# A slot table from one-hot matmuls, routing for all tokens at once, and two jobs moved to other engines, in a transformer layer with a mixture of experts

**Trace summary.** The page is one execution under the profiler, slowest core; times in us unless marked ns, Lnnn a source line. Parts: engine busy times, 40 slices in busy tenths (PEclk is TensorE's granted clock), DMA queues, the critical chain, the costliest instruction groups (busy, mean ns, idle before and its releaser), DMA issues. The chain is left out here.

```text
span 493.9 us, 9913 instructions
## 1 busy us (share of the span) xinstructions
PE 365.9 (74%) x3586; PEld 261.2 (53%) x3586; DVE 270.8 (55%) x630; ACT 218.5 (44%) x368; POOL 253.0 (51%) x303
## 2 busy tenths in 40 slices
PE   2996799999999999767443400899996899998000
PEld 0563254455455455346432400899996799997000
DVE  2633756787787787138997570334433234332394
ACT  2642056777777777923332400233332133333145
POOL 3000055666666676712677864566665366664050
PEclk9999559999999999998785555799999799999655
DMA  8799504545646543352463200223322123321815
GB/s 279 249 336 266 124 27 111 166 130 133 168 129 142 160 132 88 99 158 85 129 107 82 69 0 23 76 86 98 97 88 86 44 86 98 96 78 54 281 70 170
DMA packets 47729, 60.51 MB, mean 123 GB/s; under 512 B 6138, under 2 KB 37258, under 8 KB 47690
## 3 DMA queue, kind: packets, MB, share of 16 engines
q1 hardware_dynamic: 42122, 47.58, 33.5%
q0 software_dynamic: 5568, 12.37, 8.6%
HBM read 40.80 MB, written 18.90 MB: 121 GB/s over the span
## 5 line engine op out<-in xcount | busy, mean ns | idle before, releaser
L708 DVE TENSOR_REDUCE m<-ps 128x1 f32<-128x512 f32 (+3 forms) x176 | 102.8, 634 | 44.8 <-PE ps L985 44.7
L461 POOL TENSOR_SCALAR_AFFINE_SELECT w<-w 128x256 f32<-128x256 f32 x64 | 26.0, 406 | 101.8 <-ACT w L581 101.8
L1167 PE MATMUL ps<-w,wqkv 128*128 x564 | 70.5, 276 | 5.5 <-issue 5.4
L581 ACT ACTIVATE w<-ps 128x1024 f32<-128x1024 f32 (+1 forms) x64 | 58.5, 916 | 35.6 <-PE ps L1003 35.6
L883 DVE TENSOR_TENSOR wqkv<-wqkv 128x512 bf16<-128x512 f32 x47 | 32.5, 692 | 74.3 <-ACT wqkv L631 74.3
L1154 PE MATMUL ps<-hold_q,w 128*128 128x128 bf16 x1128 | 72.7, 222 | 0.1
L982 PE MATMUL ps<-w,hold_q 66*128 66x512 bf16 (+3 forms) x256 | 65.9, 328 | 7.7 <-DMA hold_q<-maskb 4.7
L1154 PEld LDWEIGHTS ps<-hold_q,w 128*128 x1128 | 67.0, 100 | 0.4 <-DVE hold_q L879 0.4
L511 POOL DMA_INDIRECT hold_v<-x_scr,gidx x47 | 45.1, 960 | 41.6 <-PE ps L1142 36.2
L631 ACT ACTIVATE wqkv<-ps 128x512 f32<-128x512 f32 x47 | 28.1, 598 | 82.7 <-PE ps L1154 82.7
L1167 PEld LDWEIGHTS ps<-w,wqkv 128*128 128x128 bf16 x564 | 53.7, 99 | 11.8 <-issue 5.6
(11 more groups left out here) (143 smaller groups left out, 500.9 us busy)
## 6 DMA issues: line engine op xcount, KB each, us to landing
hold_w<-W_dram SPq DMA_DIRECT2D x32, 512.0 KB, 5.1
q_scr<-w SPq DMA_DIRECT2D x16, 256.0 KB, 3.1
k_scr<-w SPq DMA_DIRECT2D x16, 256.0 KB, 3.3
hold_q<-q_scr SPq DMA_DIRECT2D x16, 256.0 KB, 3.8
w<-k_scr SPq DMA_DIRECT2D x16, 256.0 KB, 4.6
w<-y_scr SPq DMA_DIRECT2D x4, 1024.0 KB, 9.1
ax<-xT_dram SPq DMA_DIRECT2D x4, 512.0 KB, 7.5
x_scr<-hold_q SPq DMA_DIRECT2D x4, 512.0 KB, 5.0
```

What stands on the lines that cost most here:

```text
L581: act.activation(dst, src, ACT.Exp, scale=1.0 / HD ** 0.5).then_inc(exp_done, 1)
L708: dve.tensor_reduce(m8[:, g % 2, heads[0]:heads[-1] + 1, i], bank, X, ALU.max).then_inc(bank_free, 1)
L1167: ins = pe.matmul(ps[:, 4 + k, 0:H], h[:, k, c * P:(c + 1) * P], blocks[c, r], start=(n == 0), stop=(n == len(terms) - 1))
```

**Starting point.**

| what | value |
| --- | --- |
| time, median of 3 | 496.68 us |
| profiled execution: its time, its span | 496.33 us, 493.9 us |
| TensorE (PE), matmuls | 365.9 us busy, 74% |
| VectorE (DVE) | 270.8 us busy, 55% |
| ScalarE (ACT) | 218.5 us busy, 44% |
| GpSimd (POOL) | 253.0 us busy, 51% |
| scatters into the slot table, L489 | 32, 35.8 us of GpSimd |
| token gathers, L511 | 47, 45.1 us of GpSimd |

**Reference program.**

```python
def _layernorm(x, axis=-1, eps=1e-05):
    m = jnp.mean(x, axis=axis, keepdims=True)
    v = jnp.var(x, axis=axis, keepdims=True)
    return (x - m) / jnp.sqrt(v + eps)
...
# attention: 16 heads of 16, causal softmax, x is [4, 512, 256]
        qkv = jnp.einsum('bsh,oh->bso', hidden_states, w_qkv)
...
        attn = jnp.einsum('bhqk,bhkd->bhqd', probs, v)
...
        return jnp.einsum('bsh,oh->bso', attn, w_o)
...
# experts: 16, two per token, 256 -> 512 -> 256
            logits = x @ router_w
            top_vals, top_ids = jax.lax.top_k(logits, TOP_K)
            probs = jax.nn.softmax(top_vals, axis=-1)
            combine = jnp.zeros((T, NUM_EXPERTS), dtype=x.dtype)
            combine = combine.at[jnp.arange(T)[:, None], top_ids].add(probs)
            out = jnp.zeros_like(x)
            for e in range(NUM_EXPERTS):
                h = jax.nn.silu(x @ W1[e]) @ W2[e]
                out = out + combine[:, e:e + 1] * h
...
    x = _layernorm(x + _L0_attn_ref(x, L0_attn_w_qkv, L0_attn_w_o), axis=-1)
    x = _layernorm(x + _L0_ffn_ref(x, L0_ffn_router_w, L0_ffn_W1, L0_ffn_W2), axis=-1)
```

**Modification.** GpSimd no longer scatters token numbers. For each of the 32 columns of token places, VectorE writes a 128x128 one-hot of the place in a tile and a 128x48 one-hot of the tile, times the token number (in two parts, the second of which is missing for the first two columns), and TensorE adds their products into one PSUM table of 128 slots by 48 tiles. Token counts of all sequences are gathered in one PSUM bank by extra matmuls, so the positions are worked out once, for all 2048 tokens, behind the loop; so are the gates. The routing keeps per sequence the two best experts and their one-hots. ScalarE normalises x1 with a scale and a shift, which GpSimd now makes in four small operations, and the residual has two buffers by turns. All eight late low parts of W2 are made by GpSimd, where it made four and VectorE four. The expert number of a tile comes from a compare with the running tile count and a transpose.

```diff
     def norm_factor(b):
-        pool.wait_ge(var_rdy, b + 1)
...
+        s = b % 2
+        pool.wait_ge(ln_step, 2 * QT * (b + 1))
+        pool.tensor_scalar(ve[:, s, :], mv[:, s, :, 1], EPS, None, ALU.add).then_inc(rstd_step, 1)
+        pool.tensor_scalar(shift[:, s, :], mv[:, s, :, 0], -1.0, None, ALU.mult).then_inc(rstd_step, 1)
+        pool.wait_ge(rstd_step, 3 * b + 1)
+        pool.tensor_tensor(rstd[:, s, :], ve[:, s, :], mhalf[:, :], ALU.pow).then_inc(rstd_step, 1)
+        pool.wait_ge(rstd_step, 3 * b + 3)
+        pool.tensor_tensor(shift[:, s, :], shift[:, s, :], rstd[:, s, :], ALU.mult).then_inc(rstd_rdy, 1)
     norm_factor(0)
     for b in range(B):
         if b + 1 < B:
             norm_factor(b + 1)
         late_low(2 * b)
-        place_tokens(b)
...
+        late_low(2 * b + 1)
     pool.wait_ge(gidx_rdy, 1)
...
     for b in range(B):
-        act.wait_ge(x1_rdy, QT * (b + 1))
+        s, tiles = b % 2, slice(QT * b, QT * (b + 1))
+        act.wait_ge(rstd_rdy, b + 1)
+        for i in range(QT):
+            ins = act.activation(x1[:, QT * b + i, :], r1[s][:, i, :], ACT.Identity, scale=rstd[:, s, i:i + 1],
+                                 bias=shift[:, s, i:i + 1])
+        ins.then_inc(x1_rdy, 1)
         if b > 0:
             act.wait_ge(x1_out, 16 * b)
-        act.copy(x1hl[:, :, 0:H], x1[:, QT * b:QT * (b + 1), :]).then_inc(x1_hi, 1)
+        act.wait_ge(x1_rdy, b + 1)
+        act.copy(x1hl[:, :, 0:H], x1[:, tiles, :]).then_inc(x1_hi, 1)
         for c in range(KC):
             act.wait_ge(x1T_rdy, KC * b + c + 1)
             act.copy(x1T[:, c, :], ps[:, 4 + c, :]).then_inc(x1T_cp, 1)
         if b + 2 < B:
             attention_high(b + 2)
-        act.wait_ge(gexp_in, b + 1)
-        act.activation(gtmp[:, 1, :], gtmp[:, 0, :], ACT.Exp).then_inc(gexp, 1)
         for n in (2 * b, 2 * b + 1):
             act.wait_ge(wch_in[n % W_SLOTS], 16 * (TURNS + n // W_SLOTS + 1))
             act.wait_ge(pv_done, QT * GROUPS)
             _, stage, (high, _) = w2_views(E // 2 + n, n % W_SLOTS)
             act.copy(high, stage).then_inc(wch_hi, 1)
+    act.wait_ge(gexp_in, B)
+    act.activation(gtmp[:, 1, :], gtmp[:, 0, :], ACT.Exp).then_inc(gexp, 1)
...
     def residual(b):
-        dve.wait_ge(ld_x1[b % 2], 16 * (b // 2 + 1))
+        s = b % 2
+        dve.wait_ge(ld_x1[s], 16 * (b // 2 + 1))
+        if b >= 2:
+            dve.wait_ge(x1_rdy, b - 1)
         for g in range(2):
             dve.wait_ge(op_rdy, 2 * b + g + 1)
-            dve.tensor_tensor(r1[:, 2 * g:2 * g + 2, :], ps[:, 2 + g, :].rearrange("p (i n) -> p i n", i=2),
-                              xres[b % 2][:, 2 * g:2 * g + 2, :], ALU.add).then_inc(res_done, 1)
+            dve.tensor_tensor(r1[s][:, 2 * g:2 * g + 2, :], ps[:, 2 + g, :].rearrange("p (i n) -> p i n", i=2),
+                              xres[s][:, 2 * g:2 * g + 2, :], ALU.add).then_inc(res_done, 1)
         for i in range(QT):
             if i % 2 == 0:
                 dve.wait_ge(res_done, 2 * b + i // 2 + 1)
-            dve.bn_stats(st[:, i, :], r1[:, i, :]).then_inc(ln_step, 1)
+            dve.bn_stats(st[:, i, :], r1[s][:, i, :]).then_inc(ln_step, 1)
         for i in range(QT):
             dve.wait_ge(ln_step, 2 * QT * b + i + 1)
-            dve.bn_aggr(mv[:, i, :], st[:, i, :]).then_inc(ln_step, 1)
...
+            dve.bn_aggr(mv[:, s, i, :], st[:, i, :]).then_inc(ln_step, 1)
+    def route(b):
+        tiles = slice(QT * b, QT * (b + 1))
+        dve.wait_ge(lg_rdy, b + 1)
+        lg = ps[:, 6, b * QT * E:(b + 1) * QT * E].rearrange("p (i e) -> p i e", e=E)
+        for i in range(QT):
+            ins = dve.max(top[:, i, :], lg[:, i, :])
+        chain(ins)
+        dve.tensor_tensor(gtmp[:, 0, tiles], top[:, :, 1], top[:, :, 0], ALU.subtract).then_inc(gexp_in, 1)
+        for i in range(QT):
+            ins = dve.max_index(topi[:, i, :], top[:, i, :], lg[:, i, :])
+        chain(ins)
+        chain(dve.tensor_tensor(hot[:, tiles, :, :], e_f[:, :].unsqueeze(1).unsqueeze(1).to_broadcast([P, QT, TOPK, E]),
+                                topi[:, :, 0:TOPK].unsqueeze(3).to_broadcast([P, QT, TOPK, E]), ALU.is_equal))
+        dve.tensor_tensor(anyb[:, tiles, :], hot[:, tiles, 0, :], hot[:, tiles, 1, :], ALU.add).then_inc(any_rdy, 1)
     attention_low(0)
     residual(0)
     attention_low(1)
     for b in range(B):
-        tiles = slice(QT * b, QT * (b + 1))
-        dve.wait_ge(rstd_rdy, b + 1)
-        for i in range(QT):
-            dve.tensor_scalar(x1[:, QT * b + i, :], r1[:, i, :], mv[:, i, 0:1], rstd[:, i:i + 1],
-                              ALU.subtract, ALU.mult).then_inc(x1_rdy, 1)
         if b + 1 < B:
-            dve.wait_ge(x1_rdy, QT * (b + 1))
             residual(b + 1)
         dve.wait_ge(x1_hi, b + 1)
-        dve.tensor_tensor(x1hl[:, :, H:2 * H], x1[:, tiles, :], x1hl[:, :, 0:H], ALU.subtract).then_inc(x1_lo, 1)
+        dve.tensor_tensor(x1hl[:, :, H:2 * H], x1[:, QT * b:QT * (b + 1), :], x1hl[:, :, 0:H],
+                          ALU.subtract).then_inc(x1_lo, 1)
         if b + 2 < B:
             attention_low(b + 2)
...
+        route(b)
...
-    step(dve.tensor_reduce(nt[:, :], cmp, X, ALU.add))
+    dve.wait_ge(pre_rdy, 1)
+    step(dve.tensor_scalar(cnt[:, 0, :], ps[:, 7, TT * E:(TT + 1) * E], float(P - 1), None, ALU.add))
+    step(dve.tensor_scalar(cnt[:, 1, :], cnt[:, 0, :], 7, None, ALU.logical_shift_right))
+    step(dve.tensor_copy(nt[:, :], cnt[:, 1, :]))
     step(dve.tensor_tensor_scan(binc[:, :], ones_f[:, :], nt[:, :], 0.0, ALU.mult, ALU.add))
...
+    dve.tensor_scalar(lep[:, :], binc[:, :], pcol[:, 0:1], None, ALU.is_le).then_inc(plan, 1)
+    dve.tensor_tensor(first[:, :], binc[:, :], nt[:, :], ALU.subtract).then_inc(plan, 1)
+    kk[0] += 2
+    dve.wait_ge(plan, kk[0])
+    dve.tensor_reduce(colf[:, 0:1], lep[:, :], X, ALU.add).then_inc(expert_of, 1)
+    step(dve.scalar_tensor_tensor(pos[:, :, :], first[:, :].unsqueeze(1).to_broadcast([P, TT, E]), float(P),
+                                  ps[:, 7, 0:TT * E].rearrange("p (t e) -> p t e", e=E), ALU.mult, ALU.add))
+    step(dve.tensor_tensor(prod[:, :, :, :], hot[:, :, :, :],
+                           pos[:, :, :].unsqueeze(2).to_broadcast([P, TT, TOPK, E]), ALU.mult))
+    step(dve.tensor_reduce(posf[:, :, :], prod[:, :, :, :], X, ALU.add))
+    step(dve.tensor_copy(posu[:, 0, :, :], posf[:, :, :]))
+    step(dve.tensor_scalar(posu[:, 1, :, :], posu[:, 0, :, :], 7, None, ALU.logical_shift_right))
+    step(dve.tensor_copy(hi_f[:, :, :], posu[:, 1, :, :]))
+    step(dve.scalar_tensor_tensor(lo_f[:, :, :], hi_f[:, :, :], -float(P), posf[:, :, :], ALU.mult, ALU.add))
+    for t in range(TT):
+        for k in range(TOPK):
+            n = TOPK * t + k
+            dve.tensor_scalar(place[:, n, :], iota_b[:, :], lo_f[:, t, k:k + 1], None, ALU.is_equal)
+            ins = dve.tensor_scalar(tile_of[:, n, 0, :], iota_b[:, 0:J], hi_f[:, t, k:k + 1], tok_f[:, k:k + 1],
+                                    ALU.is_equal, ALU.mult)
+            if t > 0:
+                ins = dve.tensor_scalar(tile_of[:, n, 1, :], iota_b[:, 0:J], hi_f[:, t, k:k + 1], float(TOPK * P * t),
+                                        ALU.is_equal, ALU.mult)
+            ins.then_inc(pair_rdy, 1)
+    table = ps[:, 7, TABLE:TABLE + J]
+    dve.wait_ge(table_rdy, 1)
+    step(dve.tensor_scalar(ei_tmp[:, :], table, -1.0, 0.0, ALU.add, ALU.max))
     dve.tensor_scalar(gidx[:, :], ei_tmp[:, :], 1, None, ALU.logical_shift_right).then_inc(gidx_rdy, 1)
-    step(dve.scalar_tensor_tensor(ef[:, :], ps[:, 7, 0:J], float(TOPK * T), spare[:, :], ALU.is_ge, ALU.mult))
-    dve.tensor_tensor(yidx[:, :], ef[:, :], ps[:, 7, 0:J], ALU.add).then_inc(yidx_rdy, 1)
+    dve.wait_ge(expert_at, 1)
+    dve.tensor_scalar(ei[0:1, 2:], ps[0:1, 6, TABLE:TABLE + J], float(E - 1), None, ALU.min).then_inc(ei_rdy, 1)
+    step(dve.scalar_tensor_tensor(ef[:, :], table, 0.0, spare[:, :], ALU.is_equal, ALU.mult))
+    dve.scalar_tensor_tensor(yidx[:, :], table, -1.0, ef[:, :], ALU.add, ALU.add).then_inc(yidx_rdy, 1)
+    dve.wait_ge(gexp, 1)
+    dve.tensor_scalar(gtmp[:, 0, :], gtmp[:, 1, :], 1.0, None, ALU.add).then_inc(gate_step, 1)
+    dve.wait_ge(gate_step, 1)
+    dve.reciprocal(gate[:, :, 0], gtmp[:, 0, :]).then_inc(gate_step, 1)
+    dve.wait_ge(gate_step, 2)
+    dve.tensor_tensor(gate[:, :, 1], gate[:, :, 0], gtmp[:, 1, :], ALU.mult).then_inc(gate_step, 1)
...
+    def counts(b):
+        pe.wait_ge(any_rdy, b + 1)
+        pe.matmul(ps[:, 7, b * QT * E:(b + 1) * QT * E], before[:, :],
+                  anyb[:, QT * b:QT * (b + 1), :].rearrange("p i e -> p (i e)"),
+                  start=(b == 0), stop=False, skip_group_check=True)
+        for t in range(QT * b, QT * (b + 1)):
+            ins = pe.matmul(ps[:, 7, (t + 1) * E:(TT + 1) * E].rearrange("p (t e) -> p t e", e=E), onesb[:, :],
+                            anyb[:, t, :].unsqueeze(1).to_broadcast([P, TT - t, E]),
```

(133 more changed lines are left out.)

88 lines of the change are left out of this document (22 added, 66 removed).

**After the run.** The kernel now needs 3.5% less time.

The changed kernel took 479.78 us (median of four, 478.64 to 480.20), against 497.12 us for the kernel before beside it: a ratio of 0.9648, with a 95% interval of 0.9622 to 0.9673. The forecast was 474 us with a range of 465 to 484 us. The spans of the two profiled executions are 493.9 us and 477.4 us.

The account below looks back on a forecast made before the run. It took VectorE's ordered list and hand-overs, not TensorE, as the bound where the change acts: 496.7 - 17 (loop) - 6 (tail) + 0.7 (expert numbers) = 474.4 us; predicted 474 us, range 465 to 484.

Parts of the forecast that it names:

- The loop: Loop over sequences, normalising x1 and routing: three periods were to save 5.8 us each, 17 us in all.
- a period of 10.5 us: Loop, per sequence: 8.5 us of VectorE work left, counted as 10.5 us with x1's new path, instead of 16.28 us.
- The tail: Behind the loop, up to the finished slot table: 15 us instead of 21.0 us, 6 us saved.
- the 94 one-hot instructions: Tail, VectorE's one-hots for the slot table: 0.10 us each, 9.4 us, with TensorE following.
- counts: Tail, the matmuls that count tokens: about 1 us.
- the small steps: Tail, some 16 dependent small steps at about 0.25 us each: 4 us.
- the last matmul: Tail, the final matmul of the slot table: 0.5 us.
- The way to the tiles and the tiles: Behind the table: expert numbers come 0.7 us later; the 7 us before the first token transpose and expert stage unchanged.
- The rival, about 515 us: GpSimd holds the tail's 94 one-hots, 0.35 us each, 33 us; its factor chain keeps the loop at 16 us; slower 0.04.

**Why the prediction held in its sum and missed in its parts.**

**Main cause.** The kernel went from 497.1 to 479.8 us because the loop over sequences, which normalises x1 and routes its tokens, shrank from 68.55 to 48.65 us. Two lists were cut there at once: VectorE's serial position steps (the counts, gates and places of each sequence's tokens) and GpSimd's scatters into the slot table. With the steps alone put back the loop took 57.62 us. With three low parts of W2 on VectorE again it took 48.06 us, with the scatters of three sequences on top of that 60.09 us, and with the steps as well 61.70 us. Counted down from there, leaving out the scatters alone brings about 4 us, the steps alone 1.6 us, and both 13.6 us; so neither half of the change would have brought what the two bring together. The smaller part is ScalarE's normalisation: put back on VectorE it made the loop 54.38 us and the kernel 483.5 us.

One end is open. With both lists back the kernel took 499.1 us, but only 13.0 of the loop's 19.9 us had come back; another 6.9 us lay in the tail behind the loop, where the last sequence's steps and a hold by GpSimd then stood, and where the kernel before had no such time. That ScalarE's normalisation makes up the other 6.9 us of the loop fits the 5.7 us it costs alone, but it was not put back together with the two lists, nor were the second residual buffer and the old steps' hand-overs to TensorE and ScalarE.

**The loop, forecast at -17 us, measured at -19.9 us.** The prediction said that VectorE's ordered list and hand-overs bind it, and counted a period of 10.5 us between the starts of two sequences' x1, where it was 16.28 us. The three periods were 7.2, 9.9 and 9.9 us, 9.0 on average; together they fell from 48.3 to 27.0 us, and the stretches of the loop before the first start and behind the last grew by 1.5 us. The reason held, as far as it went; GpSimd's scatters were not in the sum as a cost of the loop, though with them back the normalisation factors of the third sequence waited on GpSimd from 239.2 to 246.54 us.

**The tail, forecast at -6 us, measured at +0.1 us.** This step failed. The new slot table, made by VectorE's one-hots and TensorE's matmuls, was to take 15 us where the old one took 21. The term that was mis-sized is the 94 one-hot instructions: priced at 0.10 us each, 9.4 us, from two neighbouring 128x48 starts, they took 16.0 us, 0.17 us each. The pair that gave the price had no per-partition scalar operand; the one-hots start 0.16 us apart (128 columns, one such operand), 0.20 us (48 columns, two) and 0.14 us (48 columns, one). The other terms came out near their sizes: counts 0.5 us (263.21 to 263.67; 1 was forecast), the small steps 4.1 us (263.67 to 267.72; 4), the last matmul 0.4 us (283.75 to 284.11; 0.5). That VectorE's instructions set this stretch is shown by writing 30 of them twice: from the first one-hot to the indices 20.9 us instead of 16.6. The table made by matmuls costs as much (21.1 us) as the last position steps and scatters, their landing, read back and transpose did (21.0 us); what it bought is GpSimd's time in the loop.

**The way to the tiles and the tiles, forecast at +0.7 us, cost 2.5 us more.** The expert numbers come after the table: from the indices to the first token transpose it took 7.65 us instead of 6.68 (+1.0 where 0.7 was forecast). The tiles themselves took 139.56 us instead of 137.99. The prediction took the 47 expert tiles as unchanged and had no term for that. By the trace it is TensorE's clock: the first window of 14.6 us of the tiles, in the views by window of the kernel before and of the changed kernel (from:to, length, busy us of TensorE matmuls, of its weight loads, of VectorE, ScalarE and GpSimd, granted clock, DMA share, GB/s):

```profile
310.26:324.86 14.60, 14.51 (x187) 13.74 (x188) 5.22 (x10) 4.01 (x8) 8.04 (x9) 0.87 0.25 74
```

```profile
292.00:306.60 14.60, 14.50 (x175) 13.84 (x176) 5.29 (x10) 3.51 (x7) 7.37 (x8) 0.80 0.22 65
```

TensorE is as busy, but does 175 instead of 187 matmuls: the granted clock stayed at 1.2 GHz for longer before it rose to 2.4. The step from the third tile's transposes to the fourth's took 3.93 us at a mean granted clock of 0.72 instead of 2.92 us at 0.99, and a later one, behind the loading of the second batch of expert numbers, 4.48 us at 0.63 instead of 3.92 at 0.72; most others take 2.87 in both. These two steps make up the whole 1.6 us. Why the clock rose later is not shown. The tiles took 137.5 to 138.5 us in the traces of all six variants of the changed kernel, so this excess belongs to the profiled execution of the changed kernel at least; how much of it is in its other runs stays open.

**The rival, about 515 us.** GpSimd, with twice the low parts to make, would hold VectorE's 94 one-hots at 0.35 us each, and its chain of four steps for the factors would keep a period of the loop at 16 us. The chain took 2.7 us a sequence (229.53 to 232.24 us) and the periods stayed below 10 us. The hold came in the loop and not in the tail. In three of four sequences the two small one-hot operations of the routing took 1.5 to 2.05 us each, where they take 0.29 and 0.23 us in the last sequence, after GpSimd has finished. The table's one-hots met no hold, since GpSimd's last subtraction ended at 261.99 us and they began at 267.72. With the scatters back in the loop the last subtractions came later, and a 128x512 product in the tail then took 5.22 instead of 0.69 us. The Trainium skill, page "SBUF — State Buffer", section "SBUF: two separate sides", says that VectorE and GpSimd share one pair of ports by an exclusive lock, which a VectorE operation needs in a mode that uses two ports or, against a GpSimd operation that reads SBUF, with two SBUF inputs, and that whoever comes second stands still for the whole instruction. The trace agrees: the held one-hot operations have two SBUF inputs, while the index searches on PSUM ran beside the same subtraction at 0.17 us each. Copies and casts with one SBUF input were held too (a 128x8 cast of 0.17 us took 4.39 us); the profile does not show their mode. Which of the two came second the rows leave open where this cast and the 5.22 us product are shown starting 0.15 and 0.47 us ahead of GpSimd's subtractions and are held all the same. A low part moved to GpSimd was thus paid for again as a hold: with three of them back on VectorE, at 1.22 us each, the loop took 48.06 us, 0.6 us less.

In sum, loop, tail and the way to the tiles had been forecast at -17, -6 and +0.7 us; -19.9, +0.1 and +1.0, with +1.6 for the tiles and +0.8 for the two ends, were measured in the profiled spans, -16.5 us together. The tail's miss was half made up by the loop, so 474 us came out as 479.8 us. That the time stayed within the range of 465 to 484 us is in part luck, since two steps missed in opposite directions.

**What to carry to other kernels.**

When a loop is held by one engine's ordered list, look at the list that comes next before you price a cut: here VectorE's steps alone or GpSimd's scatters alone held the loop at 58 to 60 us, and only taking both away let it fall to 49. Price a long run of small instructions by the distance of starts of an instruction with the same operands, scalars included: 0.10 against 0.17 us for each of 94 made the tail's whole forecast gain vanish. Work given to GpSimd is not free for VectorE while both read SBUF (a sum of 0.23 us took 2.05); put it where VectorE reads PSUM or waits.

**What the runs showed of the hardware.**

Small VectorE operations are paced by more than their columns: in the same stretch a 128x48 compare with two per-partition scalars holds the next start for 0.20 us, one with a single scalar and an immediate for 0.14 us, and a 128x128 compare with one scalar for only 0.16 us. In these rows the distance is the operation's own duration less about 0.1 us (0.32, 0.25 and 0.27 us), and so it is for the pair that gave the price of 0.10 us, whose first operation took 0.19 us. The runs do not show why the durations differ.

The lock between VectorE and GpSimd works in both directions: GpSimd's 128x4 sum took 0.25 us in the first sequence and 1.11 us in the second, when it began at 229.53 us beside VectorE's subtraction of 1.19 us with two SBUF inputs (229.37 us).

A stretch that leaves TensorE at the low granted clock is paid for behind it: in the changed kernel the clock was 0.50 from 264 us on and still through the first tiles, to 295.67 us, and 0.72 in the step behind them. The steps with a lower clock came at different places in the seven traces of the changed kernel and its variants, and the 47 tiles took between 137.5 and 139.6 us, a spread of 2 us, more than three low parts moved the loop.
